# Feed-forward tail of a decoder layer: hidden activations turned unfolded in three column ranges, the low-rank product on TensorE, the down projection as passes on rounded operands

## The chip, the cores and the metric

The kernel runs on all 8 cores of one Trainium2 chip (two dies, cores 0 to 3 and 4 to 7). Each core works alone on 2 of the 16 sequences (128 rows of 512 values) and holds its own copy of all weights. The metric is the device time of the slowest core, in microseconds.

## The reference

```python
# x: (16, 64, 512); per core 2 sequences = 128 rows
x = layernorm(x + autocorrelation_mix(x))            # FFT correlation, top 6 lags, softmax, delayed sum
x = layernorm(x + cross_attention(x, ctx, Wq, Wk, Wv, Wo))   # 16 query heads, 4 key/value heads, 96 wide
def qlora(x, wq, A, B):                              # rank 2
    w = tile(wq, (1, 4))                             # four equal column blocks
    return x @ w.T + (x @ A.T @ B.T) * 0.5
gate = silu(qlora(x, w1q, a1, b1))                   # w1q, w3q: (1376, 128)
up   = qlora(x, w3q, a3, b3)
x = layernorm(x + qlora(gate * up, w2q, a2, b2))     # w2q: (512, 344); hidden width 1376 = 4 * 344
```

Because the four column blocks of a tiled weight are equal, `x @ w.T` is the product of `wq` with the sum of the four quarters of `x`. For the down projection this is the sum of the four quarters, 344 wide each, of the hidden activations. The low-rank term needs all 1376 hidden values apart.

## The kernel before, in words

The program is written engine by engine by hand; semaphores alone order the engines, and each engine works its own list in order. All 128 rows of a core lie on the 128 partitions (or, turned, in the 128 columns of a matmul).

- **Opening.** TensorE repeats a bf16 matmul on a zero tile `BUSY` (`keep_busy`, 128x512) 6 times, until the folded input `FOLD` (VectorE, L750) and the DFT tables `DT` are there. Then `spectrum` (L223) runs in two parts, the correlation matmuls (L282 to L286) need ScalarE's squares and the table `CT`, and 14 more `BUSY` matmuls (L262) follow. The correlation's lags are then picked, mixed, and the rows normalised.
- **Attention.** Four groups v of heads: queries, scores, exponentials (ScalarE, `exp_scores`), normalised probabilities (`PX`), their turn on TensorE (L344), the product with the values (`attend`, L357 and L358, written to 32-column strips of the array), and the output projection (L362). That projection uses rounded operands: a weight is split in a high part (`WOH`, ScalarE) and a rest (`WOL`, GpSimd), an activation likewise (`OTH`, `OTL`), and three passes are summed. While this runs, ScalarE rounds the feed-forward weights `W13` into `W13H` in two pieces: L628 between the scores of the last group, L630 after them. GpSimd makes the rests `WOL` and then `W13L` (L694).
- **Second normalisation.** VectorE adds the projection to the rows (L882), forms `m4`, adds halves of the row into `XQ` (L886) and those into `XC` (L890), the folded, centred quarter sum. TensorE turns `XC` (L441) and then the four blocks of the centred row `XN2` (L444); 7 `BUSY` matmuls stand before. VectorE rounds the turned quarter sum into `XFH` and `XFL`. The row's scale follows from `BN_STATS` and a square root, and is applied later, in the silu.
- **Gate and up.** `gate_up(q)` is three passes (L454) for each of gate and up, for quarter q, 344 columns; the low-rank part is added by one more pass each (L458), whose input needs the product with `A13` (L468). ScalarE applies silu to a quarter (L649), VectorE multiplies (L917) into `Hb`.
- **Down.** TensorE turns and folds the quarters at once: 12 fp32 matmuls with the unit matrix (L485) add the four quarters in PSUM in three blocks of 128, 128 and 88 columns. ScalarE copies them out (L654), and 6 fp32 matmuls of 256 columns (L499) give the two halves of the down product. The low-rank term is made meanwhile without TensorE: the products of `Hb` with `A2` and their row sums on VectorE (L912) and, for one of the two rows of `a2`, on GpSimd (L702) and ScalarE (L642); then the products with `B2` and the residual (L931, L936).
- **End.** VectorE adds each half (L941), measures it (L722), and the last normalisation and two output DMAs follow.

## Time and profile before

| | |
|---|---|
| median of 3 runs | 80.28 us (79.83 to 80.84) |
| the profiled execution | 80.13 us |
| its span on the slowest core (core 5) | 78.4 us; 76.0 to 78.4 over the cores |
| time outside the span | 80.13 - 78.4 = 1.7 us |
| TensorE busy | 69.8 us (89%) |
| VectorE, ScalarE, GpSimd busy | 42.6, 48.2, 32.0 us |

The span runs from a core's first to its last instruction. A busy TensorE is not TensorE at its peak, since its ends are modelled. A wait named in brackets in a timeline is idle time of that engine just before the instruction, with the instruction that ended it. Two fp32 records (or more) can stand for one matmul of the program; the rounded ("fp32r") passes leave one record each.

### The profile page before, as it was taken

The numbers are of one execution on the slowest core, as the hardware profiler recorded it, in microseconds if no ns is written. First come the engines' busy times: TensorE is split into PE (matmuls) and PEld (weight loads), VectorE is DVE, ScalarE is ACT, GpSimd is POOL, SyncE is SP. The second block draws the span as 40 slices with busy tenths as digits, with TensorE's granted clock in tenths as the row PEclk, the third lists the DMA queues.
The fourth block names the chain that finished last, engine by engine and source line by source line (L and its number), as shares of the span: only waits on it lengthen the run. The fifth ranks groups of instructions, "written<-read, shape, count | busy, mean of one in ns | idle before, by whom it ended". The sixth has DMA issues, their size and how long they took to land.

```text
span 78.4 us, 1492 instructions; the slowest of 8 cores (76.0 to 78.4 us)
## 1 busy us (share of the span) xinstructions
PE 69.8 (89%) x546; PEld 58.1 (74%) x546; DVE 42.6 (54%) x115; ACT 48.2 (61%) x121; POOL 32.0 (41%) x21
## 2 busy tenths in 40 slices
...
PEclk9999999999999999999999999999999999999965
...
GB/s 0 256 129 259 270 311 356 292 350 335 298 326 351 364 333 346 361 154 30 244 287 270 279 269 118 306 254 92 8 0 0 0 0 0 0 0 0 0 0 134
DMA packets 4146, 14.46 MB, mean 185 GB/s; under 512 B 940, under 2 KB 1836, under 8 KB 3884
## 3 DMA queue, kind: packets, MB, share of 16 engines
...
q8 instruction: 4, 0.07, 0.3%
...
HBM read 14.05 MB, written 0.26 MB: 183 GB/s over the span
## 4 chain that ended last, share of the span: by engine, by line
PE 69%; DVE 13%; ACT 8%; DMA 4%; issue 3%; DVEq 0%
PE bank L239 14%; PE bank L362 11%; PE bank L223 7%; PE bank L454 5%; DMA XT<-in_xT 4%; PE bank L262 4%; PE bank L335 4%; PE bank L268 4%; PE bank L246 3%; PE bank L308 2%; PE bank L357 2%; PE bank L344 2%; ACT bank L607 2%; ACT WOH L589 2%; PE bank L230 2%
## 5 line engine op out<-in xcount | busy, mean ns | idle before, releaser
L690 POOL TENSOR_TENSOR WOL<-WO,WOH 128x1536 fp32r<-128x1536 f32 x4 | 13.8, 3460 | 8.5 <-ACT WOH L589 8.5
L262 PE MATMUL bank<-BUSY 128*128 128x512 bf16 x27 | 7.6, 435 | 1.2 <-DVE BUSY L746 1.2
L239 PE MATMUL bank<-XT,WQ 128*128 128x128 f32 x72 | 8.5, 275 | 0.0
L239 PEld LDWEIGHTS bank<-XT,WQ 128*128 128x128 f32 x72 | 8.3, 192 | 0.0
L512 ACT ACT_TABLE_LOAD x6 | 7.7, 1283 | 0.8 <-PEq L996 0.7
L702 POOL TENSOR_TENSOR PA<-Hb,A 128x344 f32<-128x344 f32 x3 | 3.6, 1230 | 8.2 <-DVE Hb L917 8.2
L694 POOL TENSOR_TENSOR W13L<-W,WKVR 128x688 fp32r<-128x688 f32 (+1 forms) x2 | 6.3, 3158 | 0.1
L262 PEld LDWEIGHTS bank<-BUSY 128*128 128x128 bf16 x27 | 2.8, 109 | 4.6 <-issue 1.4
L589 ACT ACTIVATE WOH<-WO 128x1536 fp32r<-128x1536 f32 x4 | 5.9, 1484 | 0.1
L607 ACT ACTIVATE bank<-bank,nb 128x128 f32<-128x128 f32 x16 | 5.4, 338 | 0.6 <-DVE nb L823 0.5
L670 POOL CAST B13H<-B 128x43 fp32r<-128x43 f32 x1 | 0.2, 219 | 13.3 <-DMA B<-in_b 13.3
L823 DVE TENSOR_REDUCE nb<-bank 128x4 f32<-128x512 f32 x4 | 2.8, 692 | 4.7 <-PE bank L335 4.7
L362 PE MATMUL bank<-WOH,OTH 128*128 128x512 f32 x12 | 4.8, 423 | 0.0
L335 PE MATMUL bank<-KC,QC 96*128 96x128 f32 x32 | 4.4, 279 | 0.2
L679 POOL TENSOR_TENSOR WKVR<-WKV,WVH 128x768 fp32r<-128x768 f32 x1 | 1.8, 1812 | 6.6 <-ACT WVH L575 6.6
L223 PEld LDWEIGHTS bank<-FOLD,DT 128*64 128x64 f32 x24 | 3.3, 226 | 1.5 <-DVE FOLD L750 1.5
L335 PEld LDWEIGHTS bank<-KC,QC 96*128 96x128 f32 x32 | 3.9, 191 | 0.6 <-issue 0.6
L362 PE MATMUL bank<-WOL,OTH 128*128 128x512 f32 x12 | 4.4, 393 | 0.0
L634 ACT ACTIVATE XN<-ROWSB,m 128x512 f32<-128x512 f32 x1 | 0.7, 721 | 5.9 <-DVE m L884 5.9
L223 PE MATMUL bank<-FOLD,DT 128*64 128x128 f32 x24 | 3.7, 426 | 0.6 <-DVE FOLD L750 0.6
L362 PE MATMUL bank<-WOH,OTL 128*128 128x512 f32 x12 | 4.1, 393 | 0.0
L223 PE MATMUL bank<-NEG,DT 128*64 128x128 f32 x16 | 4.1, 347 | 0.0
...
## 6 DMA issues: line engine op xcount, KB each, us to landing
...
```

The costliest lines, as they stand in the source:

```text
L223: ins = pe.matmul(dst[c, im * ROWS:(im + 1) * ROWS], DT[:, part, table * P + S * t:table * P + S * (t + 1)], src[:, 2 * part + k, :] if pl ...
L239: ins = pe.matmul(dst[:, m * P:(m + 1) * P], wts[:, k, m * P:(m + 1) * P], act[:, k, :], start=i == 0, stop=i == KD - 1)
L262: pe.matmul(dst[:], BUSY[:, 0:P], BUSY[:], start=True, stop=True)
L335: ins = pe.matmul(s_b[v % 2][:, u * P:(u + 1) * P], q, KC[0:HD, v, 2 * b:2 * b + 2].rearrange("p a b -> p (a b)"), start=True, stop=True)
L362: return pe.matmul(wo_acc[:], heads[:, v % 2, m, :], wts[:, v, m, :], start=start, stop=stop)
L454: pe.matmul(b[:, 0:FQ], rows[:], wts[:, q, w, :], start=i == 0, stop=False)
L512: act.activation(junk[:, n, :], epsb[:], func)
L589: act.activation(WOH[:, v], WO[:, v], ACT.Copy).then_inc(wo_hi, 1)
L607: ins = act.activation(s_b[v % 2][:, u * P:(u + 1) * P], s_b[v % 2][:, u * P:(u + 1) * P], ACT.Exp, bias=nb[:, v % 2, u:u + 1], accum_out= ...
L690: pool.tensor_tensor(WOL[:, v], WO[:, v], WOH[:, v].bitcast(F32), ALU.subtract).then_inc(wo_lo, 1)
L694: pool.tensor_tensor(W13L[:, q], W13[:, q], W13H[:, q].bitcast(F32), ALU.subtract).then_inc(w13_lo, 1)
L702: pool.tensor_tensor(PA[:, q % 2, :], Hb[:, q, :], A2[:, 1, q, :], ALU.mult).then_inc(low_prods, 1)
```

## The change

The feed-forward part is cut in three column ranges j with all four quarters in each: 115 columns of each quarter, so 460 columns (the last range is padded with zeros: 3 x 115 = 345).

- `project(j, w)` and `low_rank(j, w)` replace `gate_up` and `low_rank`: passes of 460 columns instead of 344, 24 in all instead of 32.
- `turn_hidden(j)` turns the four quarters of a range side by side into one bank (4 transposes, not folded). VectorE adds the four quarters out of that bank (`quarters_summed`, a reduction over 512 columns) and rounds the sum (`HFH`); GpSimd makes its rest (`HFL`); ScalarE copies the unfolded bank out (`turned_out`, 115x512).
- `low_hidden(j)` forms the low-rank product from the unfolded activations: 4 fp32 matmuls of a range, each into its own 32-column strip, with the stationary operand `A2T`. VectorE rounds the result (`TT`), and three more passes per half add it times `B2` to the down product.
- `down(j)` is three passes per half on rounded operands instead of one fp32 matmul. `W2` and `B2` are rounded for it: high parts on ScalarE after `W13H`, rests on GpSimd (`B2L` 512 columns, `W2L` 1536) after `W13L`. They lie in the space of `WO`'s first two groups and wait for its last reader.
- The sums of products on VectorE, GpSimd and ScalarE (L912, L702, L642) and the products with `B2` on VectorE (L931, L936) are gone; the last adds take the residual `XN2` itself.
- `W13H`'s first piece, rounded by ScalarE between the last scores, grows from 688 to 920 columns; the second shrinks from 2064 to 1840.
- The load of `A2` shrinks from 1376 KB (spread to all partitions) to 192 KB, that of `B2` from 512 to 256 KB.
- The `BUSY` matmuls at the opening go from 6 to 8.

GpSimd's list, from the rests of the attention weights on, before:

```order
L690 TENSOR_TENSOR WOL<-WO,WOH 128x1536 x4
L694 TENSOR_TENSOR W13L<-W,WKVR 128x688
L694 TENSOR_TENSOR W13L<-W,WKVR 128x2064
L702 TENSOR_TENSOR PA<-Hb,A 128x344 x3
L67 UNCONDITIONAL_BRANCH
```

and with the change:

```order
L716 TENSOR_TENSOR WOL<-WO,WOH 128x1536 x4
L720 TENSOR_TENSOR W13L<-W,WKVR 128x920
L720 TENSOR_TENSOR W13L<-W,WKVR 128x1840
L724 TENSOR_TENSOR WOL<-B,WOH 128x512
L727 TENSOR_TENSOR WOL<-W,WOH 128x1536
L732 TENSOR_TENSOR X1L<-PP,X1H 115x128 x3
L68 UNCONDITIONAL_BRANCH
```

The two subtractions of 512 and 1536 columns (`B2L`, `W2L`) now follow the rest of `W13` directly, with no wait for anything that VectorE does; the three products with `A2` are gone, and three small subtractions (`HFL`) wait for VectorE's sums.

TensorE's list from the last gate and up passes to the end, with the change (E, WM, WF hold the unfolded turned ranges, X1H and X1L the rounded sums and their rests, WOH and WOL now `W2`'s two parts):

```order
L463 MATMUL bank<-EYE,Hb 115x128 x4
L469 MATMUL bank<-E,A2T 32x128 x4
L480 MATMUL bank<-WOH,X1H 128x256 x2
L480 MATMUL bank<-WOL,X1H 128x256 x2
L480 MATMUL bank<-WOH,X1L 128x256 x2
L469 MATMUL bank<-WM,A2T 32x128 x4
L469 MATMUL bank<-WF,A2T 32x128 x4
L480 MATMUL bank<-WOH,X1H 128x256
L480 MATMUL bank<-WOL,X1H 128x256
L480 MATMUL bank<-WOH,X1L 128x256
L523 MATMUL bank<-WOH,TT 128x256
```

Where 12 fp32 turns and 6 fp32 matmuls stood at the end, the last range's turn is followed by low-rank products and down passes in turn; the last low-rank product stands ahead of the last down passes, and six passes with `TT` close the two halves.

```diff
-FW = [128, 128, 88]
-FC = len(FW)
+FC = 3
+FJ = -(-FQ // FC)
+FP = 4 * FJ
 R = 2
 LG = 32
-BW = 2 * R * F // P
+BW = 2 * R * FC * FP // P + 1
...
-        x2_b, xf_b, lora_b, g_b, u_b, hf_b, down_b = (
-            bk[3], bk[6], bk[6], [bk[0], bk[1], bk[2], bk[5]], [bk[7], bk[4], bk[6], bk[3]], [bk[7], bk[0], bk[1]], [bk[4], bk[6]])
+        x2_b, xf_b, lora_b, g_b, u_b, ht_b, t_b, down_b = (
+            bk[3], bk[6], bk[6], [bk[0], bk[1], bk[2]], [bk[7], bk[4], bk[5]], [bk[3], bk[6], bk[0]], bk[7], [bk[1], bk[4]])
...
-            load("a2", A2[:], a2.unsqueeze(0).to_broadcast([P, R, 4, FQ]))
-            load("b2", B2[:], b2.unsqueeze(0).to_broadcast([P, R, D]))
+            load("a2", A2T, a2)
+            load("b2", B2[:], b2)
...
-            keep_busy(turned[0], 6)
+            keep_busy(turned[0], 8)
...
-            def gate_up(q, parts=(0, 1)):
+            def project(j, w):
+                b = (g_b, u_b)[w][j]
                 for i, (rows, wts) in enumerate(((XFH, W13H), (XFH, W13L), (XFL, W13H))):
-                    if q == 0 and i == 2:
+                    if (j, w, i) == (0, 0, 2):
                         pe.wait_ge(xf_lo, 1)
-                    for w in parts:
-                        b = (g_b, u_b)[w][q]
-                        pe.matmul(b[:, 0:FQ], rows[:], wts[:, q, w, :], start=i == 0, stop=False)
-            def low_rank(q):
-                for w, b in ((0, g_b[q]), (1, u_b[q])):
-                    ins = pe.matmul(b[:, 0:FQ], TS[0:3 * LG, :], BS[0:3 * LG, w, q, :], start=False, stop=True)
-                ins.then_inc(gu_ps, 1)
+                    pe.matmul(b[:, 0:FP], rows[:], wts[:, j, w, :], start=i == 0, stop=False)
+            def low_rank(j, w):
+                b, done = ((g_b, gate_ps), (u_b, up_ps))[w]
+                pe.matmul(b[j][:, 0:FP], TS[0:3 * LG, :], BS[0:3 * LG, w, j * FP:(j + 1) * FP], start=False, stop=True).then_inc(done, 1)
+            def turn_hidden(j):
+                pe.wait_ge(h_done, j + 1)
+                for q in range(4):
+                    ins = pe.transpose(ht_b[j][0:FJ, q * P:(q + 1) * P], Hb[:, j, q * FJ:(q + 1) * FJ], EYE[:])
+                ins.then_inc(ht_ps, 1)
+            def low_hidden(j):
+                pe.wait_ge(ht_out, j + 1)
+                for q in range(4):
+                    ins = pe.matmul(t_b[LG * q:LG * (q + 1), 0:ROWS], A2T[0:FJ, j, q, :], HT[j][0:FJ, q * P:(q + 1) * P],
+                                    start=j == 0, stop=j == FC - 1)
+                if j == FC - 1:
+                    ins.then_inc(t_ps, 1)
+            def down(j, halves=(0, 1)):
+                pe.wait_ge(hf_hi, j + 1)
+                for i, (rows, wts) in enumerate(((HFH, W2H), (HFH, W2L), (HFL, W2H))):
+                    if i == 2:
+                        pe.wait_ge(hf_lo, j + 1)
+                    for n in halves:
+                        pe.matmul(down_b[n][:, 0:HALF], rows[0:FJ, j, :], wts[0:FJ, j, n * HALF:(n + 1) * HALF],
+                                  start=j == 0 and i == 0, stop=False)
             pe.wait_ge(xf_hi, 1)
             pe.wait_ge(w13_hi, 2)
             pe.wait_ge(w13_lo, 1)
-            gate_up(0)
+            project(0, 0)
+            project(0, 1)
             pe.wait_ge(loaded["a13"], 16)
             pe.wait_ge(x2t_out, 1)
             for k in range(KD):
                 ins = pe.matmul(lora_b[0:3 * LG, 0:ROWS], A13[:, k, :], X2T[:, k, :], start=k == 0, stop=k == KD - 1)
             ins.then_inc(ta_ps, 1)
             pe.wait_ge(w13_lo, 2)
-            gate_up(1)
-            gate_up(2, (0,))
+            project(1, 0)
             pe.wait_ge(bs_spread, 6 * 16)
             pe.wait_ge(ts_lo, 1)
-            low_rank(0)
-            low_rank(1)
-            gate_up(2, (1,))
-            low_rank(2)
-            gate_up(3)
-            low_rank(3)
-            def turn_hidden(rows, start, stop):
-                o = 0
-                for c in range(FC):
-                    ins = pe.matmul(hf_b[c][0:FW[c], 0:ROWS], rows[:, o:o + FW[c]], EYE[:], start=start, stop=stop)
-                    o += FW[c]
-                    if stop:
-                        ins.then_inc(hf_ps, 1)
+            low_rank(0, 0)
+            low_rank(0, 1)
+            low_rank(1, 0)
+            project(1, 1)
+            low_rank(1, 1)
+            project(2, 0)
+            low_rank(2, 0)
+            turn_hidden(0)
+            project(2, 1)
+            low_rank(2, 1)
+            turn_hidden(1)
             pe.wait_ge(silu_done, 2)
-            for q in range(4):
-                pe.wait_ge(h_done, q + 1)
-                turn_hidden(Hb[:, q, :], q == 0, q == 3)
-            pe.wait_ge(loaded["w2"], 16)
+            pe.wait_ge(w2_hi, 1)
+            pe.wait_ge(w2_lo, 1)
+            down(0)
+            turn_hidden(2)
+            pe.wait_ge(loaded["a2"], 16)
+            low_hidden(0)
+            down(1)
+            low_hidden(1)
+            low_hidden(2)
+            pe.wait_ge(b2_lo, 1)
             for n in range(2):
-                for c in range(FC):
-                    if n == 0:
-                        pe.wait_ge(hft_out, c + 1)
-                    ins = pe.matmul(down_b[n][:, 0:HALF], HFT[0:FW[c], c, :], W2[0:FW[c], c, n * HALF:(n + 1) * HALF],
-                                    start=c == 0, stop=c == FC - 1)
-                ins.then_inc(down_ps, 1)
+                down(2, (n,))
+                pe.wait_ge(tt_lo, 1)
+                c = slice(n * HALF, (n + 1) * HALF)
+                pe.matmul(down_b[n][:, 0:HALF], TT[:, 0, :], B2H[:, c], start=False, stop=False)
+                pe.matmul(down_b[n][:, 0:HALF], TT[:, 0, :], B2L[:, c], start=False, stop=False)
+                pe.matmul(down_b[n][:, 0:HALF], TT[:, 1, :], B2H[:, c], start=False, stop=True).then_inc(down_ps, 1)
...
+            act.wait_ge(loaded["w2"], 16)
+            act.wait_ge(wo_ps, 2 * CH)
+            act.activation(W2H, W2[:], ACT.Copy).then_inc(w2_hi, 1)
+            act.wait_ge(loaded["b2"], 16)
+            act.activation(B2H, B2[:], ACT.Copy).then_inc(b2_hi, 1)
...
-            def sum_low(q):
-                act.wait_ge(low_prods, q + 1)
-                act.activation(UNUSED[q][:, 0:FQ], PA[:, q % 2, :], ACT.Copy, scale=0.5, accum_out=t2[:, 1, q:q + 1]).then_inc(low_summed, 1)
+            for j in range(FC):
+                act.wait_ge(gate_ps, j + 1)
+                act.activation(SG[:, j, :], g_b[j][:, 0:FP], ACT.Silu, scale=RSTD[:, 1, :]).then_inc(silu_done, 1)
+            def turned_out(j):
+                act.wait_ge(hf_sum, j + 1)
+                act.activation(HT[j][0:FJ, :], ht_b[j][0:FJ, :], ACT.Copy).then_inc(ht_out, 1)
+            turned_out(0)
             act.wait_ge(rstd_done, 3)
             act.activation(XN2[:], XN2[:], ACT.Identity, scale=r4[:]).then_inc(x2n_done, 1)
-            for q in range(4):
-                act.wait_ge(gu_ps, q + 1)
-                act.activation(SG[:, q, :], g_b[q][:, 0:FQ], ACT.Silu, scale=RSTD[:, 1, :]).then_inc(silu_done, 1)
-            sum_low(0)
-            sum_low(1)
-            for c in range(FC):
-                act.wait_ge(hf_ps, c + 1)
-                act.activation(HFT[0:FW[c], c, :], hf_b[c][0:FW[c], 0:ROWS], ACT.Copy).then_inc(hft_out, 1)
-            sum_low(2)
+            turned_out(1)
+            turned_out(2)
...
-            for i, q in enumerate((slice(0, 1), slice(1, 4))):
+            for i, j in enumerate((slice(0, 1), slice(1, FC))):
                 pool.wait_ge(w13_hi, i + 1)
                 pool.wait_ge(wo_lo, KV)
-                pool.tensor_tensor(W13L[:, q], W13[:, q], W13H[:, q].bitcast(F32), ALU.subtract).then_inc(w13_lo, 1)
-            pool.wait_ge(loaded["a2"], 16)
+                pool.tensor_tensor(W13L[:, j], W13[:, j], W13H[:, j].bitcast(F32), ALU.subtract).then_inc(w13_lo, 1)
             pool.wait_ge(w13_lo, 2)
-            for q in range(3):
-                pool.wait_ge(h_done, q + 1)
-                if q >= 2:
-                    pool.wait_ge(low_summed, q - 1)
-                pool.tensor_tensor(PA[:, q % 2, :], Hb[:, q, :], A2[:, 1, q, :], ALU.mult).then_inc(low_prods, 1)
+            pool.wait_ge(wo_ps, 2 * CH)
+            pool.wait_ge(b2_hi, 1)
+            pool.tensor_tensor(B2L, B2[:], B2H.bitcast(F32), ALU.subtract).then_inc(b2_lo, 1)
+            pool.wait_ge(b2_lo, 1)
+            pool.wait_ge(w2_hi, 1)
+            pool.tensor_tensor(W2L, W2[:], W2H.bitcast(F32), ALU.subtract).then_inc(w2_lo, 1)
+            pool.wait_ge(w2_lo, 1)
+            for j in range(FC):
+                pool.wait_ge(hf_hi, j + 1)
+                pool.tensor_tensor(HFL[0:FJ, j], HF[0:FJ, j], HFH[0:FJ, j].bitcast(F32), ALU.subtract).then_inc(hf_lo, 1)
...
-            dve.wait_ge(loaded["a2"], 16)
-            dve.wait_ge(loaded["b2"], 16)
-            def low_rank_sum(i, r, q, n=1):
-                dve.wait_ge(h_done, q + n)
-                unused = UNUSED[3 + i][:, 0:n * FQ].rearrange("p (q f) -> p q f", q=n)
-                mark(dve.scalar_tensor_tensor(out=unused, in0=Hb[:, q:q + n, :], scalar=0.5, in1=A2[:, r, q:q + n, :],
-                                              op0=ALU.mult, op1=ALU.mult, accum_out=t2[:, r, i:i + 1]))
-            def hidden(q):
-                dve.wait_ge(silu_done, q + 1)
-                dve.scalar_tensor_tensor(out=Hb[:, q, :], in0=u_b[q][:, 0:FQ], scalar=RSTD[:, 1, :], in1=SG[:, q, :],
+            def hidden(j):
+                dve.wait_ge(silu_done, j + 1)
+                dve.wait_ge(up_ps, j + 1)
+                dve.scalar_tensor_tensor(out=Hb[:, j, :], in0=u_b[j][:, 0:FP], scalar=RSTD[:, 1, :], in1=SG[:, j, :],
                                          op0=ALU.mult, op1=ALU.mult).then_inc(h_done, 1)
-            for q in range(3):
-                hidden(q)
-            low_rank_sum(0, 0, 0)
-            hidden(3)
-            low_rank_sum(1, 0, 1, 2)
-            low_rank_sum(2, 0, 3)
-            low_rank_sum(3, 1, 3)
-            settle()
-            link(dve.tensor_reduce(ts2[:, 0:1], t2[:, 0, 0:3], AX.X, ALU.add))
+            def quarters_summed(j):
+                dve.wait_ge(ht_ps, j + 1)
+                dve.tensor_reduce(HF[0:FJ, j], ht_b[j][0:FJ, :].rearrange("f (q r) -> f r q", q=4), AX.X, ALU.add).then_inc(hf_sum, 1)
+                dve.wait_ge(hf_sum, j + 1)
+                dve.tensor_copy(HFH[0:FJ, j], HF[0:FJ, j]).then_inc(hf_hi, 1)
+            hidden(0)
+            hidden(1)
+            quarters_summed(0)
+            hidden(2)
+            quarters_summed(1)
+            quarters_summed(2)
+            dve.wait_ge(t_ps, 1)
+            dve.tensor_scalar(TT[:, 0, :], t_b[:, 0:ROWS], 0.5, None, ALU.mult).then_inc(tt_hi, 1)
+            dve.wait_ge(tt_hi, 1)
+            dve.scalar_tensor_tensor(out=TT[:, 1, :], in0=t_b[:, 0:ROWS], scalar=0.5, in1=TT[:, 0, :].bitcast(F32),
+                                     op0=ALU.mult, op1=ALU.subtract).then_inc(tt_lo, 1)
             dve.wait_ge(x2n_done, 1)
-            mark(dve.scalar_tensor_tensor(out=RES[:, 0, :], in0=B2[:, 0, :], scalar=ts2[:, 0:1], in1=XN2[:], op0=ALU.mult, op1=ALU.add))
-            dve.wait_ge(low_summed, 3)
-            link(dve.tensor_reduce(ts2[:, 1:2], t2[:, 1, :], AX.X, ALU.add))
-            cols = [slice(n * HALF, (n + 1) * HALF) for n in range(2)]
-            for c in cols:
-                dve.scalar_tensor_tensor(out=RES[:, 1, c], in0=B2[:, 1, c], scalar=ts2[:, 1:2], in1=RES[:, 0, c],
-                                         op0=ALU.mult, op1=ALU.add).then_inc(res_done, 1)
-            for n, c in enumerate(cols):
-                dve.wait_ge(res_done, n + 1)
+            for n in range(2):
+                c = slice(n * HALF, (n + 1) * HALF)
                 dve.wait_ge(down_ps, n + 1)
-                dve.tensor_tensor(ROWSB[:, c], down_b[n][:, 0:HALF], RES[:, 1, c], ALU.add).then_inc(rows_added, 1)
+                dve.tensor_tensor(ROWSB[:, c], down_b[n][:, 0:HALF], XN2[:, c], ALU.add).then_inc(rows_added, 1)
```

## Rows read from the trace of the kernel before

**Rows 1.** Spans of cores 2 and 5, with the mean granted TensorE clock.
```profile
core 2: 77.7 us, clock 0.987
...
core 5: 78.4 us, clock 0.978
```

**Rows 2.** Timeline of core 5 at the opening, and the page's granted clock (40 slices).
```profile
1.19 2.74 PE L262 MATMUL bank<-BUSY 128*128 128x512 bf16 x6 [1.19 <-DVE BUSY L746]
...
4.57 0.69 PE L223 MATMUL bank<-FOLD,DT 128*64 128x128 f32 x4 [0.64 <-DVE FOLD L750]
...
PEclk9999999999999999999999999999999999999965
```

**Rows 3.** Timeline: start of the second `BUSY` run on cores 5, 2 and 3.
```profile
10.04 2.32 PE L262 MATMUL bank<-BUSY 128*128 128x512 bf16 x10
...
9.28 2.97 PE L262 MATMUL bank<-BUSY 128*128 128x512 bf16 x12
...
7.67 3.18 PE L262 MATMUL bank<-BUSY 128*128 128x512 bf16 x14
```

**Rows 4.** Timeline, core 5: last scores on ScalarE, their turn on TensorE.
```profile
47.82 0.76 ACT L628 ACTIVATE WKVR<-W 128x688 fp32r<-128x688 f32 x1
48.61 0.34 ACT L607 ACTIVATE bank<-bank,nb 128x128 f32<-128x128 f32 x1
...
51.10 0.52 PEld L344 LDWEIGHTS bank<-EYE,PX 128*128 128x128 f32 x4
```

**Rows 5.** The chain that ended last, in order of time: start, us, what.
```profile
54.05 4.36 PE bank L362 x18
...
62.89 1.43 PE bank L454 x9
```

**Rows 6.** Timeline, core 5: GpSimd's last weights, then the second normalisation.
```profile
51.64 6.27 POOL L694 TENSOR_TENSOR W13L<-W,WKVR 128x688 fp32r<-128x688 f32 x2
...
58.23 1.68 PE L262 MATMUL bank<-BUSY 128*128 128x512 bf16 x7
...
59.24 0.42 DVE L886 TENSOR_TENSOR XQ<-ROWSB 128x256 f32<-128x256 f32 x1
...
59.69 0.35 DVE L890 SCALAR_TENSOR_TENSOR XC<-XQ,m 128x128 f32<-128x128 f32 x1
```

**Rows 7.** Groups by shape: shapes, count | busy, mean ns | idle before.
```profile
L690 POOL TENSOR_TENSOR WOL<-WO,WOH 128x1536 fp32r<-128x1536 f32 x4 | 13.8, 3460 | 8.5 <-ACT WOH L589 8.5
...
L823 DVE TENSOR_REDUCE nb<-bank 128x4 f32<-128x512 f32 x4 | 2.8, 692 | 4.7 <-PE bank L335 4.7
...
L685 POOL TENSOR_TENSOR X1L<-XT,X1H 128x512 fp32r<-128x512 f32 x1 | 1.3, 1266 | 0.1
```

**Rows 8.** VectorE's and GpSimd's products, core 5: timeline; last row min/median/max ns.
```profile
68.13 0.86 DVE L912 SCALAR_TENSOR_TENSOR VB<-Hb,A 128x688 f32<-128x688 f32 x1
...
68.92 1.24 DVE L912 SCALAR_TENSOR_TENSOR CORR<-Hb,A 128x344 f32<-128x344 f32 x1
...
70.09 0.51 DVE L912 SCALAR_TENSOR_TENSOR REP<-Hb,A 128x344 f32<-128x344 f32 x1
...
L702 POOL TENSOR_TENSOR PA<-Hb,A x3: 929/1192/1570, 66.1 to 68.2; 128x344 f32<-128x344 f32 x3
```

**Rows 9.** Stretches after the last matmul, core 7 and then core 6 (third last number: granted clock).
```profile
72.50:73.00 0.50, 0.01 (x1) 0.00 (x0) 0.47 (x3) 0.00 (x0) 0.00 (x0) 1.00 0.00 0
...
74.50:75.00 0.50, 0.00 (x0) 0.00 (x0) 0.29 (x3) 0.20 (x1) 0.00 (x0) 0.59 0.00 0
...
71.25:75.00 3.75, 0.00 (x0) 0.00 (x0) 3.13 (x11) 0.29 (x1) 0.00 (x0) 1.00 0.00 0
```

**Rows 10.** Timeline, core 5: strips of `attend`, then turn and the first half's add.
```profile
53.19 0.11 PEld L357 LDWEIGHTS bank<-PT,VB 128*32 128x32 f32 x1 [0.37 <-issue]
...
66.86 2.82 PE L485 MATMUL bank<-EYE,Hb 128*128 128x128 f32 x24
...
72.48 0.42 DVE L941 TENSOR_TENSOR ROWSB<-bank,PP 128x256 f32<-128x256 f32 x1
```

More of the change, by code:

```diff
@@ L80, in decoder_layer @@
                 first_use.enter_context(nc.sbuf_tensor(name, [P] + shape, dt))
-                for name, shape, dt in (("WQ", [KV, KD, G * HD], F32), ("WO", [KV, CH, D], F32), ("W13", [4, 2, FQ], F32),
+                for name, shape, dt in (("WQ", [KV, KD, G * HD], F32), ("WO", [KV, CH, D], F32), ("W13", [FC, 2, FP], F32),
                                         ("WKV", [2, KD, KV * HD], F32), ("DT", [KD, HALF], F32), ("FOLD", [KD, ROWS], F32),
                                         ("SQ", [4, ROWS], F32), ("WVH", [R * 4 * FQ], F32R)))
-        WOH, WOL, W13L = sb("WOH", [KV, CH, D], F32R), sb("WOL", [KV, CH, D], F32R), sb("W13L", [4, 2, FQ], F32R)
+        WOH, WOL, W13L = sb("WOH", [KV, CH, D], F32R), sb("WOL", [KV, CH, D], F32R), sb("W13L", [FC, 2, FP], F32R)
         WKVR = sb("WKVR", [2 * KD * KV * HD], F32R)
-        W13H = WKVR[:, 0:8 * FQ].rearrange("p (q w f) -> p q w f", q=4, w=2)
+        W13H = WKVR[:, 0:FC * 2 * FP].rearrange("p (j w f) -> p j w f", j=FC, w=2)
+        W2H, W2L, B2H, B2L = WOH[:, 0], WOL[:, 0], WOH[:, 1, 0], WOL[:, 1, 0]
         WVL = WKVR[:, KD * KV * HD:].rearrange("p (k f) -> p k f", k=KD)
         OTL = sb("OTL", [KD * HALF], F32R)[:, 0:2 * CH * ROWS].rearrange("p (a m r) -> p a m r", a=2, m=CH)
-        X1H, X1L, A2 = sb("X1H", [KD, ROWS], F32R), sb("X1L", [KD, ROWS], F32R), sb("A2", [R, 4, FQ])
+        X1H, X1L = sb("X1H", [KD, ROWS], F32R), sb("X1L", [KD, ROWS], F32R)
+        A2T = sb("A2T", [R * 4 * FQ])[:, 0:FC * 4 * LG].rearrange("p (j q m) -> p j q m", j=FC, q=4)
+        HFH, HFL = X1H[:, 0:FC], X1L[:, 0:FC]
         WVH = WVH[:, 0:KD * KV * HD].rearrange("p (k f) -> p k f", k=KD)
```

49 lines of the change are left out of this document (29 added, 20 removed).

## The prediction

> **What bounds the kernel now.** I read the spans of the cores first. They differ by 2.4 us, and the slowest, core 5, ends 0.7 us behind core 2 [rows 1]. The opening makes this difference: the second run of `BUSY` matmuls starts at 10.04 on core 5, 9.28 on core 2 and 7.67 on core 3 [rows 3], and span minus that start is 68.4 on cores 5 and 2 alike [rows 1, 3]. So everything behind the opening costs the same on each core. The slice row shows a high granted clock from the start, but 6 matmuls of 512 columns fill 2.74 us, 0.43 each, which is the 1.2 GHz level [rows 2]; the 10 of core 5 at 10.04 fill 2.32 us, 0.23 each, 2.4 GHz [rows 3].
>
> Behind it, the chain of waits runs through TensorE: 18 projection passes without a pause to the second normalisation (0.242 each for 512 columns), nine gate/up passes of 344 columns at 0.159 [rows 5]. Between them stands a stretch in which VectorE alone carries the path: `XQ` at 59.24, `XC` at 59.69 [rows 6]. At the end, turn (66.86, 2.82 us) and down product bring the first half to VectorE at 72.48 [rows 10], while VectorE's own low-rank sums fill the same time, so that neither has much to give alone.
>
> **The change, part by part.** The sum is made against the profiled execution, 80.13 us (span 78.4 and 1.73 around it), 0.15 under the median of 80.28.
>
> *Opening.* Two more `BUSY` matmuls at 0.43 end at about 4.65. On core 5 TensorE stood idle 0.64 before it began at 4.57 [rows 2], so they delay it by under 0.1, and TensorE has no pause before `spectrum`. All cores do the same work there, so the earlier second runs of cores 2 and 3 are work at the high level and earlier tables [rows 3]: core 5 stayed low longest. If steady work brings its rise earlier, core 5 falls back to core 2's opening, 9.28: 10.04 - 9.28 = 0.76. Lower end: 10.04 - 7.67 = 2.37, were no core later than core 3 [rows 3]; core 2 is held there by a table's arrival, so I don't take it. Upper end: +0.1. I take **-0.7**.
>
> *ScalarE between the last scores.* `W13H`'s first piece took 0.76 for 688 columns, and the exponentials began 0.03 after it [rows 4]. 232 more columns cost 0.76 x 232 / 688 = 0.26. The probabilities are turned at 51.10 as soon as they come [rows 4], and TensorE has no pause from there to the normalisation. Between 0 and 0.26: **+0.2**. The second piece shrinks by as much. The new rounding of `W2` and `B2` (two more ScalarE copies, about 2 us) lies in ScalarE's idle time after it, before the centred row; without that cover it would cost its 2 us.
>
> *GpSimd across the second normalisation.* This decides. `W13L` ends at 51.64 + 6.27 = 57.91 [rows 6], and its two pieces are as long in sum as before (2760 against 2752 columns). `B2L` follows at once: 1.27 for 512 columns [rows 7], 58.05 to 59.3. Then `W2L`, 3.46 for 1536 columns [rows 7]: from 59.4 to 62.9. VectorE wants `XQ` at 59.24 + 0.2 = 59.44 and `XC` 0.45 later [rows 6]. Both read two operands from SBUF, as L912 does. What these do to GpSimd's subtractions and products can be read where L912 meets L702 [rows 8]. The product of 688 columns, in progress when GpSimd's third is issued at 68.2, takes its plain 0.86; the next, 344 columns, takes 1.24 where the same shape takes 0.51 after GpSimd is done; and GpSimd's third takes 1.57 instead of 0.93. So its 1.57 is 0.7 of waiting and 0.9 of work, and VectorE's 1.24 is 0.73 of waiting for that work: one stands still while the other runs, in order of arrival. Here, if `XQ` comes first it runs, GpSimd's waiting `W2L` takes over at 59.85, and `XC` (ready at 59.89) stands until about 63.1; if `W2L` comes first, both stand until 62.8. `XC` ends at 63.4 to 63.6 instead of 60.04: **+3.4**, bounds 0 (no meeting) and 3.6. Queued behind `XC` on VectorE are `XFH`, `XFL` and the row's statistics; on TensorE the turns of `XC` and `XN2`, then every gate/up pass; on ScalarE the turned row, the root and the silu. All of them move.
>
> The Trainium skill (SBUF — State Buffer, "SBUF: two separate sides") calls the port pair that VectorE and GpSimd share an exclusive lock, held for the whole instruction, which also an operation with two SBUF inputs needs against a GpSimd operation that reads SBUF. By it the wait is the rest of `W2L`, the sum as it stands; the other reading of the rows, a shared rate, is rival 2.
>
> *The clock after that stall.* `BUSY` ends at 58.23 + 1.68 + 0.2 = 60.1 [rows 6]; the next matmul comes at 63.5: 3.4 us without work. After the last matmul of the program (72.5) core 7's granted clock falls within 74.5 to 75.0 (mean 0.59), 2.1 us later; on core 6 it still reads 1.00 3.75 us after [rows 9]. So on some cores the level falls to 1.2 GHz before the projections. How long it stays low I bound by the opening. Core 5 began at 1.19 [rows 2] and runs high at 10.04 [rows 3]: at most 8.8 us, of which half is lost, 4.4. Core 3 is 2.37 us earlier, which at half speed means 4.7 us less of the low level: 8.8 - 4.7 = 4.1, loss 2.0. A part of the stretch can lie in the idle time, up to 63.5 - 62.2 = 1.3 with a fall 2.1 us after 60.1, which makes the 2.0 a 1.4; and the loss is 0 if no late core falls. The slowest of eight counts; near the short end, since the openings of most cores are: **+1.8**.
>
> *Gate and up.* 32 passes of 344 columns become 24 of 460. With 0.159 for 344 and 0.242 for 512 [rows 5], 460 gives 0.216: 24 x 0.216 = 5.2 against 32 x 0.159 = 5.1. **+0.1**, the whole of it on the path.
>
> *Turn, sums, down.* Before, the turns begin at 66.86, when the gate/up passes end, and the add is at 72.48 [rows 10]. Now, at 2.4 GHz and on before's time axis: the last gate/up pass is out at 67.9 (66.86, + 0.1 for the passes, + 0.5 for range 0's turn among them, four like those of rows 4, + 0.25 for a later low-rank input behind the longer first passes, + 0.15 to land); product (460 columns, 0.7) 68.7; VectorE's two open sums of range 1 are 0.69 [rows 7] + 0.3 to 69.7; range 2 is turned by TensorE after `down(0)`, 69.7, summed 70.45 and rounded 70.7; ScalarE's copy 71.05. The strips: `attend`'s 24 records of 32 columns last 54.05 - 53.19 = 0.86 [rows 5, 10], 0.036 each, against 2.82 / 24 = 0.12 for the turns in full width; a range's 8 records take 0.3, `T` is there at 71.5; `TT` and its rest, twice 0.3, 72.2; three passes with it (256 columns, about 0.12) 72.6, add at 72.7. The second half is ready at 73.4, under VectorE's first add. So +0.3 against 72.48, less the 0.1 already counted: **+0.2**. Bounds: -0.5 (down passes and copies closer than I put them) to +1.6 (strips in sequence: 24 x 0.12 - 24 x 0.036 = 2.0, of which two thirds at the end). VectorE loses its low-rank sums; what is late next is this sequence sum, copy, product, `TT`. GpSimd's small rests (`HFL`, about 0.45) end before their passes. The smaller loads of `A2` and `B2`: nothing, they arrived long before the end.
>
> Sum: -0.7 + 0.2 + 3.4 + 1.8 + 0.1 + 0.2 = +5.0; 80.13 + 5.0 = **85.1 us**.
>
> **Rivals.** About 2%, 78.7 to 81.9, is what a measurement can tell from no change.
> 1. *The stall, but the clock holds* on the cores that end last: 85.1 - 1.8 = 83.3. For it: core 6 [rows 9]. Against: of eight cores the last counts. Chance 0.20.
> 2. *A shared rate*: `XQ` and `XC` run at half speed beside `W2L`, 0.77 us become 1.54, no clock fall: 80.13 - 0.7 + 0.2 + 0.8 + 0.3 = 80.7. Against: the 0.86 of rows 8 shows no stretch beside GpSimd. Chance 0.09.
> 3. *No meeting*: `W2L` starts after `XC` or doesn't hold it; 80.13 - 0.4 + 0.2 = 79.9. It decides where `W2L` starts later than 59.9, half a microsecond after my time. Chance 0.11.
> 4. *Faster*: no meeting, the opening at 8.7 on every core (-1.3), the tail at its lower bound (-0.5): 80.13 - 1.3 + 0.2 + 0.1 - 0.5 = 78.6. It decides if the rise comes before `spectrum` everywhere. Chance 0.07.
> 5. *The strips don't overlap*, on top of the stall: 85.1 + 1.4 = 86.5. Against: `attend` [rows 10]. Chance 0.03.
>
> **How the numbers follow.** Forecast, stall with clock fall: 0.50, at 85.1. Slower is the forecast with rivals 1 and 5: 0.73, and a part of rival 2 at its longer end makes 0.74. Within 2%: rivals 2 and 3 and half of 4: 0.22. Faster: half of rival 4: 0.04. Range: it leaves out rivals 2 to 4 mostly (low end 81.2 keeps rival 2's longer end), holds 83.3, and reaches to 85.1 + 1.6 (a longer low stretch, of the 4.4 - 1.8 = 2.6 that its bound allows) + 0.4 of the tail's = 87.1.
>
> **What would show it.** GpSimd's 1536-column subtraction starts near 59.4 relative to core 5's axis and `XQ` or `XC` shows 3 to 4 us instead of 0.42 or 0.35, with TensorE idle for 3.4 before the turn of `XC`. Granted clock at 0.5 in some cores behind it, passes of 460 columns at 0.4 instead of 0.21. Second `BUSY` run no later than 9.3 on any core. Strips: 8 records in 0.3. If `XC` takes 0.35, the forecast is wrong by its largest term.

## The result and the profile after

The changed kernel takes 85.06 us (median of 4 runs, 84.91 to 85.61) against 80.33 us for the kernel before in the same session (79.83 to 80.84). The ratio of the runs is 1.063, with a 95% interval of 1.056 to 1.070. It is slower by some 6%. The forecast was 85.1. The ratios, here and below, leave out the executions in a slower state and the medians do not, so that two medians can differ more than their ratio says.

The profiled execution took 84.98 us, with a span of 83.2 on the slowest core. The spans of the cores are given with their mean granted TensorE clock:

```profile
core 2: 83.0 us, clock 0.950
...
core 4: 83.2 us, clock 0.965
core 5: 81.1 us, clock 0.981
```

Before, the slowest core was there at 78.4 with a clock of 0.978 [rows 1]. Now the cores fall apart in two kinds: cores 1 and 5 end at 80.7 and 81.1, the others at 81.8 to 83.2. The opening has to be taken off first, as in the prediction. The second run of `BUSY` starts at 9.22 on core 4 and at 8.98 on core 5, so that span minus opening is 74.0 and 72.1. Before it was 68.3 to 68.4 on every core [rows 1, 3]. Two things were added behind the opening: 3.7 us, which core 5 shows alone, and 1.9 more on core 4.

The first of them stands in the timeline of core 4 (start, us, engine, line, operation, and in brackets the idle time before it with what ended it):

```profile
57.17 1.27 POOL L724 TENSOR_TENSOR WOL<-B,WOH 128x512 fp32r<-128x512 f32 x1
...
58.53 3.51 POOL L727 TENSOR_TENSOR WOL<-W,WOH 128x1536 fp32r<-128x1536 f32 x1
...
58.60 3.72 DVE L916 TENSOR_TENSOR XQ<-ROWSB 128x256 f32<-128x256 f32 x1
...
62.35 0.35 DVE L920 SCALAR_TENSOR_TENSOR XC<-XQ,m 128x128 f32<-128x128 f32 x1
62.76 0.33 PE L442 MATMUL bank<-EYE,XC 128*128 128x128 f32 x1 [3.48 <-DVE XC L920]
```

`XQ`, 0.42 us before [rows 6], now takes 3.72. GpSimd's `W2L` was issued 0.07 earlier and works until 62.04; `XQ` ends 0.28 later, and `XC`, which comes after it, takes its plain 0.35. So one instruction of VectorE carries the whole stall, and TensorE stands idle for 3.48 us until `XC` can be turned. On all eight cores `W2L` is 0.04 to 0.07 ahead of `XQ`, and `XQ` takes 3.63 to 3.76.

The second addition stands in the stretches behind it, on core 4 (the columns: us, then busy time and count of TensorE, its weight loads, VectorE, ScalarE, GpSimd; then the granted clock, the DMA share and GB/s):

```profile
59.50:62.50 3.00, 0.00 (x0) 0.00 (x0) 2.96 (x2) 0.00 (x0) 2.53 (x1) 1.00 0.00 0
62.50:63.50 1.00, 0.74 (x6) 0.55 (x6) 0.54 (x3) 0.00 (x0) 0.00 (x0) 1.00 0.00 0
63.50:67.00 3.50, 3.50 (x13) 3.14 (x13) 1.96 (x9) 2.38 (x4) 0.00 (x0) 0.52 0.00 0
67.00:70.00 3.00, 2.83 (x15) 2.30 (x14) 1.16 (x3) 1.18 (x2) 0.00 (x0) 0.99 0.00 0
```

and on core 5:

```profile
62.00:67.00 5.00, 4.39 (x25) 3.65 (x26) 3.23 (x13) 2.56 (x5) 0.00 (x0) 1.00 0.00 0
```

On core 4 TensorE does nothing for three microseconds. The granted clock stays at its full value, 2.4 GHz, until TensorE has already taken up its work, and only then is it 0.52 of full for 3.5 us, the 1.2 GHz level. On core 5, with the same pause, it stays at 1.00. The chain of waits of core 4 (start, us, what) has the first six gate/up passes of 460 columns at

```profile
63.53 2.49 PE bank L454 x6
```

and that of core 5 has the same six at 1.47. What the low level costs can be read from the start of `XC` to VectorE's first add at the end, on core 4 and then on core 5:

```profile
77.14 0.42 DVE L965 TENSOR_TENSOR ROWSB<-bank,XN 128x256 f32<-128x256 f32 x1 [0.78 <-PE bank L525]
...
62.03 0.35 DVE L920 SCALAR_TENSOR_TENSOR XC<-XQ,m 128x128 f32<-128x128 f32 x1
...
75.25 0.42 DVE L965 TENSOR_TENSOR ROWSB<-bank,XN 128x256 f32<-128x256 f32 x1 [0.78 <-PE bank L525]
```

Core 4 needs 77.14 - 62.35 = 14.79, core 5 needs 75.25 - 62.03 = 13.22: the low level costs core 4 1.6 us. The other 0.3 of the 1.9 is not the clock's: 0.1 lies ahead of `XC`, and 0.2 behind the add (6.06 to the end of the span on core 4, 5.85 on core 5). On the other cores the same stretch takes 13.20 (core 1), 14.26 (core 0), 14.6 to 14.8 (cores 3 and 7) and 15.4 to 15.5 (cores 2 and 6), so that the low level costs 1.0 to 2.3 where it comes.

### The profile page after: what moved, and what is told of

Same layout as the page of the kernel before. It is cut to its first block, busy times and chain, and to the rows that moved or that the text cites. A ratio compares the mean times of both kernels' runs of the same rounds, so it can differ in the third digit from the quotient of the medians.

```text
span 83.2 us, 1521 instructions; the slowest of 8 cores (80.7 to 83.2 us)
## 1 busy us (share of the span) xinstructions
PE 71.0 (85%) x562; PEld 57.3 (69%) x564; DVE 44.4 (53%) x109; ACT 49.4 (59%) x116; POOL 34.6 (42%) x23
## 4 chain that ended last, share of the span: by engine, by line
PE 67%; DVE 12%; DMA 7%; ACT 7%; issue 2%; SPq 1%; DVEq 0%
PE bank L240 13%; PE bank L363 11%; DMA CT<-in_ctab 7%; PE bank L454 5%; DVE XQ L916 4%; PE bank L263 4%; PE bank L336 4%; PE bank L269 3%; PE bank L247 3%; PE bank L224 2%; PE bank L480 2%; PE bank L345 2%; PE bank L309 2%; PE bank L358 2%; ACT bank L631 2%
## 5 line engine op out<-in xcount | busy, mean ns | idle before, releaser
L263 PE MATMUL bank<-BUSY 128*128 128x512 bf16 x27 | 8.2, 454 | 1.3 <-DVE BUSY L776 1.2
L732 POOL TENSOR_TENSOR X1L<-PP,X1H 115x128 fp32r<-115x128 f32 x3 | 1.4, 459 | 12.0 <-DVE X1H L948 12.0
L720 POOL TENSOR_TENSOR W13L<-W,WKVR 128x920 fp32r<-128x920 f32 (+1 forms) x2 | 6.3, 3157 | 0.1
L696 POOL CAST B13H<-B 128x44 fp32r<-128x44 f32 x1 | 0.2, 219 | 13.2 <-DMA B<-in_b 13.2
L916 DVE TENSOR_TENSOR XQ<-ROWSB 128x256 f32<-128x256 f32 x1 | 3.7, 3719 | 0.0
L671 ACT ACTIVATE SG<-bank,RSTD 128x460 f32<-128x460 f32 x3 | 1.8, 642 | 3.2 <-PE bank L458 3.2
L727 POOL TENSOR_TENSOR WOL<-W,WOH 128x1536 fp32r<-128x1536 f32 x1 | 3.5, 3508 | 0.1
L358 PE MATMUL bank<-PT,VB 128*32 128x192 f32 x48 | 3.5, 334 | 0.0
```

The source lines that it names most:

```text
L263: pe.matmul(dst[:], BUSY[:, 0:P], BUSY[:], start=True, stop=True)
L358: pe.matmul(out[HPC * c:HPC * (c + 1), b], dims, heads[:, 0:CH], start=True, stop=True)
L720: pool.tensor_tensor(W13L[:, j], W13[:, j], W13H[:, j].bitcast(F32), ALU.subtract).then_inc(w13_lo, 1)
L916: mark(dve.tensor_tensor(XQ[:], quarters[:, :, 0], quarters[:, :, 1], ALU.add))
```

## The experiments

Each experiment is an edit of the changed kernel, but for `before_busy8`, which is one of the kernel before. They were run in two sessions, each with 23 runs of the kernel before beside them: `w2l_late`, `stall_warm`, `busy6` and `before_busy8` (median of the kernel before 80.39), and the other four (80.30). Across sessions the ratios are the safer comparison.

### The stall removed: w2l_late

```diff
             pool.wait_ge(w2_hi, 1)
+            pool.wait_ge(rstd_done, 3)
             pool.tensor_tensor(W2L, W2[:], W2H.bitcast(F32), ALU.subtract).then_inc(w2_lo, 1)
```

> The changed kernel with GpSimd's W2L subtraction held until the second normalisation's scale is done. Theory (exclusive use of the port by W2L): XQ takes 0.42 again instead of 3.7, TensorE is not idle, the clock does not fall: 85.1 - 3.3 - 1.9 = 79.9, the same as before within 1%. Shared rate: the stall was a slowdown of XQ alone, same result here. Rival (the stall has another cause, ScalarE's or a DMA's): stays at 85.1. W2L then ends near 66.5 and must not delay the down passes (first one at about 68.5).

Measured: 80.03 us (79.64 to 80.32, 12 runs), ratio 1.006 (1.002 to 1.010). Timeline of core 6:

```profile
58.79 0.41 DVE L917 TENSOR_TENSOR XQ<-ROWSB 128x256 f32<-128x256 f32 x1
...
59.24 0.35 DVE L921 SCALAR_TENSOR_TENSOR XC<-XQ,m 128x128 f32<-128x128 f32 x1
59.65 0.33 PE L442 MATMUL bank<-EYE,XC 128*128 128x128 f32 x1 [0.17 <-DVE XC L921]
...
62.10 0.22 DVE L765 SCALAR_TENSOR_TENSOR y<-y,vh 128x1 f32<-128x1 f32 x1
...
62.87 3.54 POOL L728 TENSOR_TENSOR WOL<-W,WOH 128x1536 fp32r<-128x1536 f32 x1 [4.21 <-DVE r L931]
...
71.36 0.29 DVE L960 SCALAR_TENSOR_TENSOR TT<-bank,TT 128x128 fp32r<-128x128 f32 x1
71.70 0.39 PE L523 MATMUL bank<-WOH,TT 128*128 128x256 f32 x1 [0.19 <-DVE TT L960]
71.93 0.28 PE L524 MATMUL bank<-WOL,TT 128*128 128x256 f32 x1
...
72.43 0.42 DVE L966 TENSOR_TENSOR ROWSB<-bank,XN 128x256 f32<-128x256 f32 x1 [0.78 <-PE bank L525]
```

One wait on GpSimd takes 5.0 us off (ratio 1.006 instead of 1.063). `W2L` starts behind the last small VectorE operation that reads two SBUF operands, still lasts 3.54, and ends before the first down pass asks for it at 67.7. Span minus opening is 68.9, against 72.1 with the stall alone and 68.4 before. So behind the opening all of the slowdown but half a microsecond is the meeting of `W2L` with `XQ` and what follows from it.

### The stall kept, the clock held: stall_warm

```diff
-            keep_busy(x2_b, 7)
+            keep_busy(x2_b, 22)
```

> The changed kernel with 22 instead of 7 BUSY matmuls ahead of the turn of XC, so that TensorE works through VectorE's stall. Theory: the stall of XQ (3.7 us) stays, but no core's granted clock falls to 0.5 behind it; span minus start of the second BUSY run becomes 72.1 on every core as on cores 1 and 5 now, and the time 85.1 - 1.9 = 83.2. Rival (the clock costs nothing on the path, the spread between cores has another cause): 85.1. If the matmuls run past XC, up to 0.3 more.

Measured: 83.70 us (83.11 to 84.65, 4 runs), ratio 1.051 (1.041 to 1.061). Core 3, the slowest in the profiled execution, in its timeline, and the stretch behind the stall in the columns of the windows above:

```profile
8.92 0.49 PE L283 MATMUL bank<-CT,SQ 128*128 128x129 f32 x2 [1.11 <-DMA CT<-in_ctab]
...
58.30 4.92 PE L263 MATMUL bank<-BUSY 128*128 128x512 bf16 x22
...
59.30 3.73 DVE L916 TENSOR_TENSOR XQ<-ROWSB 128x256 f32<-128x256 f32 x1
...
63.06 0.35 DVE L920 SCALAR_TENSOR_TENSOR XC<-XQ,m 128x128 f32<-128x128 f32 x1
...
76.26 0.42 DVE L965 TENSOR_TENSOR ROWSB<-bank,XN 128x256 f32<-128x256 f32 x1 [0.79 <-PE bank L525]
```

```profile
62.50:70.00 7.50, 7.09 (x40) 5.52 (x39) 5.11 (x16) 3.61 (x7) 0.25 (x1) 1.00 0.00 0
```

The stall is whole (3.73), TensorE is kept busy through it, and the granted clock behind it stays at 1.00 on every core. Span minus opening is 72.1 to 72.3 on all eight, close to the 72.4 and 72.1 that the undisturbed cores 1 and 5 had in the changed kernel. From `XC` to the first add it is 13.2 on all eight (76.26 - 63.06 on core 3), as on those two. That isolates the clock fall: 1.6 on core 4, 2.2 to 2.3 on cores 2 and 6. The time is 0.5 above the 83.2 that was expected. In the profiled execution an opening accounts for it: the slowest core began its second `BUSY` run late, at 9.91, because its table `CT` arrived at 8.92.

### One lock or a shared rate: w2l_six

```diff
-            pool.tensor_tensor(W2L, W2[:], W2H.bitcast(F32), ALU.subtract).then_inc(w2_lo, 1)
+            for p in range(6):
+                j, c = p // 2, slice(HALF * (p % 2), HALF * (p % 2 + 1))
+                pool.tensor_tensor(W2L[:, j, c], W2[:, j, c], W2H[:, j, c].bitcast(F32), ALU.subtract).then_inc(w2_lo, 1)
```

(and 6 instead of 1 in the two waits for `w2_lo`)

> The changed kernel with W2L's subtraction of 1536 columns cut into six of 256 columns, same work in all. Theory (whoever starts holds the port for its whole instruction, in order of arrival): a piece costs 0.19 + 256 x 2.16 ns = 0.74 us alone, so XQ waits at most one piece and XC at most one more. XQ and XC show 0.5 to 1.2 us each, together about 0.9 us more than 0.77, TensorE's pause stays under 2 us and no clock falls: 85.1 - 3.3 - 1.9 + 1.0 = 80.9. Rival (a shared rate or a stall until GpSimd's list is empty): XQ stays at 3.7 us, 85.1 or more.

Measured: 80.47 us (80.42 to 80.99, 4 runs), ratio 1.016 (1.007 to 1.026). Timeline of core 6:

```profile
58.73 4.46 POOL L729 TENSOR_TENSOR WOL<-W,WOH 128x256 fp32r<-128x256 f32 x6
58.77 0.97 DVE L918 TENSOR_TENSOR XQ<-ROWSB 128x256 f32<-128x256 f32 x1
...
59.78 0.70 DVE L922 SCALAR_TENSOR_TENSOR XC<-XQ,m 128x128 f32<-128x128 f32 x1
```

The start is as close as in the changed kernel and the total work is the same, but `XQ` waits 0.55 and `XC` 0.35: the rest of one piece each (a piece takes 0.73 to 0.90 here), not 3.3. The 3.72 of the changed kernel was already far more than the double of 0.42 that half a rate would give, and no shared rate, however uneven, would care how the work is cut. VectorE waits for the instruction in progress to end, and gets its turn between two of them. The price of cutting is GpSimd's: 4.46 us instead of 3.5.

### How late is late enough: w2l_after_xc

```diff
             pool.wait_ge(w2_hi, 1)
+            pool.wait_ge(row_folded, 1)
             pool.tensor_tensor(W2L, W2[:], W2H.bitcast(F32), ALU.subtract).then_inc(w2_lo, 1)
```

> The changed kernel with W2L held only until XC is done, so that it meets the row's scale instead (products of one column with two SBUF operands). Theory: XQ and XC are free; the first one-column product with two SBUF operands waits for the end of W2L, about 3.5 us after XC, near 1 us late; TS and the low-rank input follow late by as much, and the silu with them: 79.9 + 0.7 = 80.6. Rival (one column does not meet it): 79.9, as with W2L after the scale.

Measured: 80.66 us (80.42 to 80.73, 4 runs), ratio 1.017 (1.008 to 1.025); span minus opening 69.65 to 69.9, some 0.85 more than with the later wait. Timeline of core 7:

```profile
59.60 3.53 POOL L728 TENSOR_TENSOR WOL<-W,WOH 128x1536 fp32r<-128x1536 f32 x1 [1.08 <-DVE XC L921]
...
60.18 0.29 DVE L925 TENSOR_TENSOR XFL<-bank,XFH 128x128 fp32r<-128x128 f32 x1
60.39 0.74 DVE L753 BATCH_NORM_STATS2 st<-ROWSB 128x6 f32<-128x256 f32 x2
...
61.93 1.21 DVE L765 SCALAR_TENSOR_TENSOR y<-y,vh 128x1 f32<-128x1 f32 x1
```

`XQ` and `XC` are free. But a product of a single column in the computation of the row's scale, 0.22 us in `w2l_late`, now takes 1.21, until `W2L` is done. The row's statistics, read from one SBUF operand, and its reciprocal run beside `W2L` and are not held, nor is `XFL`, which has one operand in PSUM and one in SBUF. So in this trace the size of the operation does not decide; that it reads two SBUF operands does.

### The weight piece between the scores: w13_late

```diff
-                if v == KV - 1:
-
-                    act.wait_ge(loaded["w13"], 16)
-                    act.activation(W13H[:, 0], W13[:, 0], ACT.Copy).then_inc(w13_hi, 1)
                 exp_scores(v)
+            act.wait_ge(loaded["w13"], 16)
+            act.activation(W13H[:, 0], W13[:, 0], ACT.Copy).then_inc(w13_hi, 1)
             act.activation(W13H[:, 1:], W13[:, 1:], ACT.Copy).then_inc(w13_hi, 1)
```

(on top of `w2l_late`)

> W2L held until the row's scale is done, and W13H's first piece (920 columns, about 1.0 us on ScalarE) moved behind the last exponentials. Theory: the last exponentials start 0.45 us earlier than in the changed kernel and TensorE's second normalisation starts 0.2 to 0.3 earlier, 80.03 - 0.25 = 79.8; span minus start of the second BUSY run 68.9 - 0.25 = 68.65. Rival (TensorE is full there and waits for nothing): 80.03, 68.9.

Measured: 79.78 us (79.42 to 80.67, 12 runs), ratio 1.005 (1.001 to 1.010). Span minus opening is 68.8 to 69.0, against the 68.9 of `w2l_late`: this expectation missed. With the piece gone from between the scores, the last probabilities are ready 0.4 sooner, but TensorE is at work and ends their turn only 0.1 sooner; `XQ` starts 49.3 behind the opening on seven of the cores, where `w2l_late` has 49.4. The ratio is that of `w2l_late` (1.006), so the quarter microsecond between the two medians, which come from two sessions, is no gain of this edit.

### A shorter sequence at the end: tail_short

```diff
-                act.wait_ge(hf_sum, j + 1)
+                act.wait_ge(hf_sum if j < 2 else ht_ps, j + 1)
...
+            act.wait_ge(t_ps, 1)
+            act.activation(TT[:, 0, :], t_b[:, 0:ROWS], ACT.Copy, scale=0.5).then_inc(tt_hi, 1)
...
                 dve.wait_ge(ht_ps, j + 1)
+                if j == 2:
+                    dve.wait_ge(ht_out, 3)
...
-            dve.wait_ge(t_ps, 1)
-            dve.tensor_scalar(TT[:, 0, :], t_b[:, 0:ROWS], 0.5, None, ALU.mult).then_inc(tt_hi, 1)
```

(on top of `w13_late`: the last range is copied out before VectorE sums it, and ScalarE makes `TT`'s high part)

> As w13_late, and in the last range ScalarE copies the unfolded turned bank before VectorE sums it, and the high part of the low-rank result is formed on ScalarE. Theory: the tail's chain is sum, copy, low-rank product, TT in sequence; with the copy first the low-rank product comes 0.7 earlier, and the first add 0.5 to 0.6 earlier: 79.8 - 0.55 = 79.2, span minus second BUSY run 68.1. Rival (down passes or the rest of the sum bound it): 79.8.

Measured: 79.68 us (79.41 to 80.03, 12 runs), ratio 1.005 (1.001 to 1.009); span minus opening 68.8 to 68.95, the same as without the edit. This expectation missed too. Timeline of core 2:

```profile
69.31 0.69 DVE L949 TENSOR_REDUCE PP<-bank 115x128 f32<-115x512 f32 x1 [0.96 <-ACT WF L673]
...
70.34 0.46 POOL L733 TENSOR_TENSOR X1L<-PP,X1H 115x128 fp32r<-115x128 f32 x1 [1.46 <-DVE X1H L951]
...
71.72 0.42 DVE L966 TENSOR_TENSOR ROWSB<-bank,XN 128x256 f32<-128x256 f32 x1 [0.79 <-PE bank L525]
```

The copy, 0.59, came sooner, but VectorE's sum waited 0.96 for it. GpSimd's rest of that sum then ended at 70.80 and took the place of the low-rank product as what the last down passes wait for. From `XC` to the first add these cores need 13.2, as without the edit: the two branches behind the last turn are about equally long, and to put one ahead of the other moves nothing.

### The opening, in both directions: busy6 and before_busy8

```diff
-            keep_busy(turned[0], 8)
+            keep_busy(turned[0], 6)
```

> The changed kernel with 6 instead of 8 BUSY matmuls at the opening. Theory: the two extra matmuls bring the rise to 2.4 GHz forward on the cores that stayed low longest, and the slowest opening (start of the second BUSY run) goes back from 9.2 to about 10.0: 85.9 us (+0.8), with passes at 0.43 us on one or two cores until 9 to 10 us. Rival: the earlier openings were chance or the tables' arrival, and nothing changes: 85.1.

Measured: 85.64 us (84.88 to 85.84, 6 runs), ratio 1.077 (1.069 to 1.084), against 85.06 and 1.063 (1.056 to 1.070) of the changed kernel. That points the way that was expected, but the two intervals touch, and the profiled execution, at 84.88, is no longer than that of the changed kernel. What this run shows is in its trace. Core 6 began its second run of `BUSY` at 9.54, and its timeline shows why:

```profile
8.24 0.80 PE L283 MATMUL bank<-CT,SQ 128*128 128x129 f32 x2
...
9.54 1.67 PE L263 MATMUL bank<-BUSY 128*128 128x512 bf16 x7
```

Two records in 0.80 where the higher level takes 0.49, and no wait for the table ahead of them: this core was still at 1.2 GHz at 8.2 and until about 8.8. The other way round, in the kernel before:

```diff
-            keep_busy(turned[0], 6)
+            keep_busy(turned[0], 8)
```

> The kernel before with 8 instead of 6 BUSY matmuls, nothing else. Theory: the slowest core's opening falls from 10.0 to about 9.2, 79.6 us (-0.7, ratio 0.991). Rival: 80.3, ratio 1.00.

Measured: 79.35 us (79.00 to 79.66, 12 runs), ratio 0.996 (0.992 to 1.000), a gain of 0.4% at the edge of what can be told from none. The medians lie further apart, 79.35 against 80.39, because of the slowest core: in none of these 12 runs does a core's span exceed 77.9, and in 18 of the 23 runs of the kernel before at least one core is at 78.4 or more. That is what a late opening does to a core, but those 23 runs have no trace, so that it was the opening is argued and not shown. Core 1 is the slowest in the profiled execution, at 77.9 (0.6 to 0.7 of it is lost between its opening and `XQ`; why is open); its timeline:

```profile
6.91 0.37 PE L223 MATMUL bank<-NEG,DT 128*64 128x128 f32 x1
7.11 0.27 PE L223 MATMUL bank<-FOLD,DT 128*64 128x128 f32 x1
...
8.86 0.81 PE L262 MATMUL bank<-BUSY 128*128 128x512 bf16 x3
```

No core begins later than 8.86, where core 5 of the kernel before began at 10.04 [rows 3]. The matmuls of `spectrum` go from 0.37 to 0.27 at about 7. Over the eight profiled executions with 8 `BUSY` at the start, 64 cores, no matmul at the low level begins later than 6.9. With 6 of them (the kernel before and `busy6`), 3 of 16 cores stay low until 8.8 to 9.8.

## Why the prediction came out as it did

The forecast came true in its main mechanism and within 0.2 us in its terms, but two small steps were mis-sized, and where the clock falls was right for three of the six cores on which it fell. The sum was +5.0 and the profiled executions differ by 84.98 - 80.13 = 4.85. Its terms, in their order:

- **Opening, forecast -0.7.** Core 4, which ends last, began at 9.22 instead of 10.04: -0.82. The reason was right in that steady work at the start ends the low level sooner (`busy6`, `before_busy8`). What holds the later cores now is the arrival of `CT`, and this varies: over the eight profiled executions with 8 `BUSY` the latest core begins at 8.8 to 9.9. That it was 9.22 here, close to the forecast 9.28, is luck:

```profile
8.22 0.49 PE L283 MATMUL bank<-CT,SQ 128*128 128x129 f32 x2 [0.90 <-DMA CT<-in_ctab]
```

- **The weight piece between the scores, forecast +0.2.** Mis-sized. `XQ` starts 0.18 later behind the opening, which looks like the term, but only 0.1 of it is: the turn of the last probabilities ends 0.1 later than before, and `w13_late` takes this 0.1 back and no more. The rest lies behind the turn: the 18 projection passes take 4.43 instead of 4.36 [rows 5]; why is open. The step that failed was to put nearly all of the 0.26 of longer copy on the path.
- **The stall, forecast +3.4.** `XQ` +3.30, `XC` nothing. On the prediction's axis (core 4 plus 0.82) `W2L` started at 59.35 and `XQ` at 59.42, for which it had 59.4 and 59.44. `w2l_late` shows the stall's removal, `w2l_six` that it is the rest of an instruction. This is the exclusive lock of the Trainium skill (SBUF — State Buffer, "SBUF: two separate sides"), and here the trace agrees to the piece: 0.55 and 0.35 of waiting behind pieces of 0.73 to 0.90, against 3.30 behind one of 3.51.
- **The clock, forecast +1.8.** 1.6 on core 4, 2.2 to 2.3 on cores 2 and 6, 1.0 to 1.6 on cores 0, 3 and 7, nothing on 1 and 5. The bound by the opening carried. The prediction let part of the low stretch lie in the idle time, with a fall 2.1 us after the last matmul [rows 9]. So it was on cores 2, 6 and 0, where the clock fell in the pause (on core 2 at about 61.0, 2.3 us after the last `BUSY` matmul); on cores 3, 4 and 7 it fell when TensorE was at work again. The prediction also added the latest opening and the clock loss as if one core had both. It need not: core 4 ends last by its opening of 9.22, and cores 2 and 6, which lost 0.7 more, began at 8.6 and end 0.2 earlier.
- **Gate and up, forecast +0.1.** A pass of 460 columns takes 0.21 at the high level (three in 0.62 to 0.64 in the chain of core 5), so an estimate for all is 24 x 0.21 = 5.0 against the 5.1 of before: nothing. What was measured is this term and the next together.
- **The tail, forecast +0.2.** Slightly too small. From `XQ` to the first add `w2l_late` needs 72.43 - 58.79 = 13.64, the kernel before 72.48 - 59.24 = 13.24 [rows 6, 10]: +0.4 where the prediction had 0.3 with the gate/up term. (Its own times give less: 72.7 - 72.48 is 0.2, which it wrote as 0.3.) The strips were right: 8 records in 0.35 in the chain, for a forecast 0.3. The step that failed is the last one. From `TT`'s rest to the add it counted 0.5, three passes and their landing; the rows of `w2l_late` show `TT` ready at 71.36 + 0.29 = 71.65, the first pass at 71.70, the second 0.23 behind it where 0.12 was counted, and the add at 72.43: 0.78.

The sum by the measured terms is -0.82 + 0.18 + 3.30 + 1.6 + 0.4 = 4.7; with 0.1 more behind the last adds of core 4 (6.06 us to the end of its span, 5.92 on core 5 before) it is the 4.8 by which the spans differ. The errors of the terms, none above 0.2, partly cancel; that the median came within 0.1 of the forecast is luck. Of the rivals, the one in which the clock holds is what `stall_warm` built (83.3 forecast, 83.70 measured), and the one with no meeting is `w2l_late` (79.9 and 80.03). The shared rate is ruled out by `w2l_six`, strips in sequence by their 0.35.

It remains open why cores 1 and 5 kept their clock through the same pause; they show nothing in the trace that the others lack.

And what did the change itself bring? Without the stall it stands at 80.03, and by span minus opening at 68.9 against 68.4: the new tail is not shorter than the old one, although it takes VectorE's low-rank sums away. They lay beside TensorE's work, and the sequence of turn, sum, copy, product and `TT` that took their place is as long. The one part that pays, if little (ratio 0.996), is the two more `BUSY` matmuls, and these pay without the rest.
